# Four normalisations moved from VectorE to GpSimd, and the work behind the attention rearranged, in an adaLN transformer block on one core

## The chip, the core and the metric

The kernel runs on one core of a Trainium2 chip. The metric is the time of one execution on the device in microseconds (us): the median of three runs of the kernel before is 1099.7 us, the lowest 1097.02 and the highest 1099.82. The engines are TensorE (PE in the profile, with PEld for its weight loads), VectorE (DVE), ScalarE (ACT), GpSimd (POOL) and SyncE (SP), which only issues DMAs here. Each engine works through its own list of instructions in order, and semaphores make one list wait for another.

## What is computed

x holds 32 batches of 256 tokens with 128 features. Per batch there are four normalisations over the features, here called a, b, c and d:

```python
h = _layernorm(x) * (1 + ca) + sa                 # a
q = softmax(h @ Wq, -1); k = softmax(h @ Wk, -2); v = h @ Wv
x = x + ga * ((q @ (k.T @ v * scale) / 128) @ Wo + bo)
h = _layernorm(x) * (1 + cb) + sb                 # b
xn = _ln(h, ln1_g, ln1_b)                         # c
# 16 heads of 8: scores, softmax, context
x3 = h + ctx @ Wo + bo
xt = _ln(x3, ln2_g, ln2_b)                        # d
probs = softmax(xt @ gate_w)                      # 8 experts, the best one is taken
moe = best expert's gelu MLP(xt) * max(probs)
rm = shared gelu MLP(xt); coef = softmax(xt @ coef_w + coef_b)
out = x + gb * (x3 + moe * coef[0] + rm * coef[1])
```

## The kernel before

**Attention.** A pipeline of 39 iterations t, unrolled (`drive`), each cut into 16 slots. In an iteration eight stages work on eight different batches: LOAD (batch t), FRONT (t-1: the linear attention), NORM (t-2), SPREAD, MAX, EXP (the heads' scores, one head per slot), BACK (t-6) and ROUTE. The tables `JOBS` and `STEPS` (L74 to 86) give each job of a stage its slot; every engine's function walks the slots and issues what its tables say, so the slot sets the order in each engine's list. All jobs that pass through PSUM share two work banks in turns.

A normalisation has three parts. VectorE takes the statistics (`moments`, L1150: bn_stats and bn_aggr for two tiles of 128 tokens). GpSimd makes 1/sqrt(var + eps) (`rstd`, L1492). VectorE then computes (x - mean) * rstd, one tensor_scalar of 128x128 per tile (`normalise`, L1158). The PE transposes the result: xn of norm_a at slot 0 of the next iteration (job x_T, `front`, L684), xc of norm_c at slot 12 (h_T, L727) and xm of norm_d at slot 13 (moe_in_T, L763). norm_b is only multiplied and shifted by GpSimd (L1602). The normalisations stand at slots 14 (a), 3 (b), 8 (c) and 11 (d).

GpSimd's list in an iteration is, by slots: the split of the second half of the maxima (before slot 0), rstd_b and h2b (0), part of the split of q and k (1, L1556), norm_b's factors (3), a scatter of one tile's tokens to the sorted buffer by indirect DMA (4, L1585), rstd_c (6), the split of the first half of the maxima (8), rstd_d, x3 times the gate and the addition into res (9, L1618 to 1623), another scatter (10), the copy of xm into keep (11, L1626), rstd_a (12), y_lin times its gate and the addition into res (14, L1594, 1596), the copy of xmT into moe_in_T (14, L1629) and a part of the split of q and k (15, L1553). The scatters run from t=11 on.

**Behind the attention.** The shared expert's MLP runs on all tokens in 16 groups of four tiles (`shared_up`, `shared_down`). Six groups (`FILL`) are put among and behind the last iterations (`fill_turn`, `fill_rest`); ScalarE copies their raw output into moe_in_T (`raw_out`, L929). Then 71 tiles of sorted tokens go through their experts (`drive_tiles`, L399: eight tiles unrolled, a loop of 14 turns with four tiles each, the rest unrolled). Per tile the PE does four up matmuls, a transpose and four down matmuls; VectorE copies the expert's weights into a ring (`stage_weights`, L1379) and adds the bias to the output (`moe_out`, L1394); GpSimd scatters the rows. Ahead of this loop VectorE computes the gate softmax over all tiles (L1417 to 1433), with ScalarE's exponential between its steps (L1058). In tiles 4 to 7 ScalarE's queue loads the gates gb of eight batches each (L1084).

At the end the other ten groups of the shared MLP run, SP reads the experts' rows back (`fin`, L591), GpSimd scales them by the gate weights (L1655), and VectorE finishes group after group in `output_order` (L1443): bias, factor, plus fin, times gb, plus res. A group that is not filled early is emptied from its PSUM bank by the first of these steps, and the PE waits for that bank two groups later.

Of the kernel before, what the change touches and what calls it, by code (L numbers as in the profile page):

```python
# [55 lines left out]
NB = 4  # L56
# [40 lines left out]
FILL = 6  # L97
FILL_AT = {(37, 0): 1, (37, 3): 1, (37, 7): 1, (37, 8): 4, (37, 13): 1, (37, 15): 1, (38, 7): 2}
# [57 lines left out]
def adaln_block(nc, x_d, c_d, wmod_d, wqkv_lin_d, wo_lin_d, bo_lin_d, vec_d, wqkv_d, bqk_d, bv_d, wo_d, bo_d,  # L156
                wlog_d, blog_d, w1_d, b1_d, w2_d, b2_d, out_d):
    with ExitStack() as ctx:
# [113 lines left out]
        xm = take([TPB, D])  # L272
        xmT = take([S])
        rows_in = xm[0:NVEC, 0, :]
# [48 lines left out]
        def sems(names):  # L323
# [11 lines left out]
         o_rec_ready, h2b_ready, x3_scaled, res_ready, kept) = sems(  # L335
             "x_loaded ga_loaded modb_loaded gb_loaded max_full max_done exp_full exp_done pv_done q_max_ready "
             "k_max_ready recips y_scaled x1_ready h_scaled h2_ready qk_split split_stored qk_spread oT_ready "
             "o_rec_ready h2b_ready x3_scaled res_ready kept")
# [11 lines left out]
         stage_ready, moe_up_full, moe_gelu_done, moe_y_full, moe_y_taken, slot_copied, meta_taken, gb_all_loaded,  # L350
         fin_scaled, out_stored) = sems(
             "route_step before_ready tables pads_ready pads_cast soft_step soft_exp experts_loaded up_full "
             "gelu_done down_full down_taken shared_step shared_added tile_T_full tile_T_ready weight_step "
             "stage_ready moe_up_full moe_gelu_done moe_y_full moe_y_taken slot_copied meta_taken gb_all_loaded "
             "fin_scaled out_stored")
        sorted_sem = [sem(f"sorted{n}") for n in range(2)]
        rows_in_loaded = [sem(f"rows_in_loaded{n}") for n in range(NB)]
        moe_scattered = [sem(f"moe_scattered{n}") for n in range(NB)]
        fin_loaded = [sem(f"fin_loaded{n}") for n in range(GROUPS // 2)]
# [79 lines left out]

        def out_steps(i):  # L440

            order = output_order()
            return 3 * i + sum(g < FILL for g in order[:i + 1])
# [47 lines left out]
        def _(sp):  # L491
# [98 lines left out]
            tiles = 2 * GT  # L590
            for g in range(GROUPS // 2):  # L591
# [10 lines left out]
        def _(pe):  # L602
# [143 lines left out]
            def back(t, slot):  # L746
# [16 lines left out]
                if slot == SLOT["moe_in_T"]:  # L763
                    pe.wait_ge(norm_d, 2 * b + 2)
                    transpose_tiles(t, "moe_in_T", [xm[:, n, :] for n in range(TPB)])
                if slot == SLOT["logits"]:
                    w = open_bank(t, "logits")
                    taken(pe, t, "moe_in_T")
                    for n in range(TPB):
                        last = pe.matmul(w[:, n * NL:(n + 1) * NL], xmT[:, n * P:(n + 1) * P], w_log[:],  # L770
# [18 lines left out]
            def shared_up(g, cs):  # L789

                for c in cs:
# [3 lines left out]
                    if g == 0 and c == 0:  # L795
                        pe.wait_ge(kept, 2 * FILL * GB)
# [110 lines left out]
        def _(act):  # L907
# [131 lines left out]
            def back(t, slot):  # L1039
# [13 lines left out]
            for unit in fill_rest():  # L1053
# [3 lines left out]

            act.wait_ge(soft_step, 4)  # L1058
            act.activation(logit[:].rearrange("p t n -> p (t n)"), logit[:].rearrange("p t n -> p (t n)"), ACT.Exp
                           ).then_inc(soft_exp, 1)  # L1060
# [20 lines left out]
            def moe_step(k, n):  # L1081
                if isinstance(k, int) and k == 1:
                    batches = B // NB
                    act.dma_start(gb_all[:, n * batches:(n + 1) * batches, :],  # L1084
                                  mod_dram[n * batches:(n + 1) * batches, 3, :].unsqueeze(0)
                                  .to_broadcast([P, batches, D])).then_inc(gb_all_loaded, 16)
# [617 lines left out]
```

## Time and profile before

| | |
|---|---|
| median of three runs | 1099.7 us (1097.02 to 1099.82) |
| the profiled execution | 1098.6 us |
| its span in the trace | 1096.8 us |
| mean granted TensorE clock | 0.936 |
| busy: PE, DVE, ACT, POOL | 962.4, 813.8, 667.7, 614.5 us |
| attention, to the last exponentials | about 0 to 810 us |
| shared groups put ahead, then 71 expert tiles | about 810 to 1009 us |
| ten shared groups and the output | about 1009 to 1097 us |

Busy time counts an instruction from start to end; PE's instructions are pipelined, so two of them can overlap. In lists in order of time each row has the start, the time until the last of the merged instructions ends, the engine, the line, the operation, output and input with their shapes and the number of instructions merged. A bracket gives the idle time of the engine just ahead of the row and the instruction that ended it.

### The profile page before, as it was taken

The page shows a single profiled execution, that of the slowest core. Times are in us where ns is not written, and L with a number is a line of the kernel's source. Part 1 is how long each engine was busy: PE and PEld are TensorE (multiplying, and loading weights), DVE is VectorE, ACT ScalarE, POOL GpSimd, SP SyncE. Part 2 cuts the span into 40 slices and gives each one's busy share as a digit, 9 for nine tenths or more (in the row PEclk, how much of TensorE's full clock was granted, in tenths as well). Part 3 has the DMA queues.
Part 4 walks back from the last instruction along what each step waited for, and adds up shares of the span by engine and source line. Part 5 has one row for each costly group of instructions (what it writes and reads, how often), then busy time and mean ns, then how long its engine had stood idle before and what let it go on. Part 6 is the DMA issues. An engine that isn't in the chain of part 4 may idle for free.

```text
span 1096.8 us, 25488 instructions
## 1 busy us (share of the span) xinstructions
PE 962.4 (88%) x7774; PEld 690.4 (63%) x7774; DVE 813.8 (74%) x2223; ACT 667.7 (61%) x1616; POOL 614.5 (56%) x1113
## 2 busy tenths in 40 slices
PE   3678899999889998999988999898889789999797
PEld 1455666666566665666656666565456689998575
DVE  3468888988879998898888999886534356664796
ACT  1227666766667767676666776665454567776332
POOL 0435555666666776676666677665365145454700
PEclk7559999999999999999999999999699899999999
DMA  3142333232333333332233333333042242221621
GB/s 86 51 118 82 88 96 96 82 86 82 95 94 106 89 86 98 108 99 86 82 94 96 104 94 85 91 86 92 22 143 83 63 99 67 65 74 53 181 68 58
DMA packets 103541, 96.77 MB, mean 88 GB/s; under 512 B 11013, under 2 KB 95255, under 8 KB 98823
## 3 DMA queue, kind: packets, MB, share of 16 engines
q1 hardware_dynamic: 93687, 83.23, 27.1%
q0 software_dynamic: 4576, 9.42, 2.5%
q10 hardware_dynamic: 5168, 2.75, 1.1%
q8 instruction: 57, 0.93, 0.4%
q14 instruction: 53, 0.43, 0.1%
HBM read 67.78 MB, written 26.71 MB: 86 GB/s over the span
## 4 chain that ended last, share of the span: by engine, by line
PE 61%; DVE 17%; ACT 7%; issue 6%; DMA 5%; SPq 2%; POOL 1%; DVEq 0%; ACTq 0%; POOLq 0%
PE bank L675 9%; PE bank L653 7%; DVE arena L1231 7%; PE bank L882 5%; PE bank L642 5%; PE bank L872 5%; PE bank L630 5%; PE bank L810 4%; DVE arena L1162 4%; PE bank L799 4%; PE bank L691 3%; PE bank L710 2%; PE bank L734 2%; ACT arena L1002 2%; ACT arena L949 2%
## 5 line engine op out<-in xcount | busy, mean ns | idle before, releaser
L949 ACT ACTIVATE arena<-bank 128x512 f32<-128x512 f32 x512 | 303.6, 601 | 177.1 <-PE bank L642 172.7
L1231 DVE TENSOR_REDUCE arena<-bank 128x2 f32<-128x512 f32 x512 | 341.7, 680 | 93.0 <-PE bank L653 87.1
L653 PE MATMUL bank<-big 72*128 72x256 bf16 x1024 | 204.2, 282 | 26.6 <-DVE arena L1231 15.2
L642 PE MATMUL bank<-big 75*128 75x256 bf16 x1024 | 198.5, 275 | 2.7 <-ACT arena L949 1.8
L653 PEld LDWEIGHTS bank<-big 72*128 72x128 bf16 x1024 | 82.8, 101 | 117.1 <-issue 46.3
L675 PE MATMUL bank<-arena 128*32 128x256 f32 x2048 | 146.7, 407 | 0.8 <-ACT arena L949 0.6
L1649 POOL DMA_INDIRECT moe_out<-arena x71 | 70.9, 998 | 92.8 <-DVE arena L1403 80.6
L642 PEld LDWEIGHTS bank<-big 75*128 75x128 bf16 x1024 | 99.9, 99 | 21.3 <-ACT arena L949 4.0
L630 PE MATMUL bank<-ident,arena 128*128 128x128 f32 x512 | 93.8, 286 | 20.7 <-DVE arena L1162 11.7
L1078 ACT ACTIVATE arena<-bank,arena 128x128 f32<-128x128 f32 x284 | 81.2, 369 | 36.4 <-PE bank L872 36.3
L926 ACT ACTIVATE arena<-bank,vecs_T 128x512 f32<-128x512 f32 x64 | 43.9, 688 | 74.5 <-PE bank L799 72.9
L675 PEld LDWEIGHTS bank<-arena 128*32 128x32 f32 x2048 | 56.0, 114 | 52.8 <-issue 28.0
L630 PEld LDWEIGHTS bank<-ident,arena 128*128 128x128 f32 x512 | 59.5, 145 | 38.9 <-issue 32.1
L1585 POOL DMA_INDIRECT sorted_tokens<-keep,slot_u x64 | 69.9, 1092 | 21.2 <-issue 11.0
L872 PE MATMUL bank<-arena 128*128 128x128 f32 x568 | 78.7, 283 | 2.2 <-ACT arena L1069 1.8
L882 PE MATMUL bank<-arena 128*128 128x128 f32 x568 | 75.5, 277 | 0.0
L872 PEld LDWEIGHTS bank<-arena 128*128 128x128 f32 x568 | 71.2, 197 | 3.8 <-ACT arena L1069 2.0
L810 PEld LDWEIGHTS bank<-w_shared,arena 128*128 128x128 f32 x512 | 60.6, 196 | 15.9 <-issue 10.8
L1495 POOL TENSOR_SCALAR rs_d<-mv_d 128x2 f32<-128x2 f32 x32 | 7.0, 220 | 113.1 <-DVE mv_d L1156 113.1
L882 PEld LDWEIGHTS bank<-arena 128*128 128x128 f32 x568 | 69.3, 193 | 0.1
L810 PE MATMUL bank<-w_shared,arena 128*128 128x128 f32 x512 | 61.8, 280 | 8.3 <-DVE arena L1452 6.7
L1383 DVE COPY arena<-big 128x1156 f32 x71 | 54.3, 764 | 11.2 <-issue 1.6
(197 smaller groups left out, 1900.6 us busy)
## 6 DMA issues: line engine op xcount, KB each, us to landing
big<-split_qk SPq DMA_DIRECT2D x192, 192.0 KB
split_qk<-arena SPq DMA_DIRECT2D x64, 192.0 KB, 2.3
arena<-sorted_tokens SPq DMA_DIRECT2D x71, 64.5 KB
res<-in_x SPq DMA_DIRECT2D x32, 128.0 KB, 2.5
arena<-mod_rows SPq DMA_DIRECT2D x64, 64.0 KB, 2.9
arena<-mod_rows SPq DMA_DIRECT2D x32, 128.0 KB, 3.1
big<-in_w SPq DMA_DIRECT2D x16, 256.0 KB, 5.1
big<-moe_out SPq DMA_DIRECT2D x8, 512.0 KB, 6.9
```

The lines of the kernel that those rows point to most:

```text
L630: last = pe.transpose(w[0:src.shape[1], n * P:(n + 1) * P], src, ident[:])
L642: last = pe.matmul(exp_bank[h % 2][:, k * S:(k + 1) * S], k_all[0:ALL_ROWS, buf, h, k * P:(k + 1) * P], q_all[0:ALL_ROWS, buf, h, :], star ...
L653: last = pe.matmul(max_bank[h % 2][:, q * S:(q + 1) * S], q_all[0:QK_ROWS, buf, h, q * P:(q + 1) * P], k_all[0:QK_ROWS, buf, h, :], start= ...
L675: last = pe.matmul(o_bank[h // HALF][32 * j:32 * j + 32, g * S:(g + 1) * S], va[:, buf, k, h * VW:h * VW + 32], probs[:, probs_slot(ring, ...
L810: last = pe.matmul(down_bank(g)[:, m * D:(m + 1) * D], hid[:, g % 2, c, m * P:(m + 1) * P], w_shared[:, FFN + c * P:FFN + (c + 1) * P], st ...
L872: last = pe.matmul(bank[2 + n][:, c * P:(c + 1) * P], staged[:, n, c * P:(c + 1) * P], tile_T[:, n, :], start=True, stop=True)
L882: last = pe.matmul(bank[6 + n % 2][:, 0:D], hid_moe[:, n, c, :], staged[:, n, FFN + c * P:FFN + (c + 1) * P], start=(c == 0), stop=(c == F ...
L949: act.activation(probs[:, probs_slot(r, slot), :], exp_bank[slot % 2][:], ACT.Exp, scale=ATT_SCALE).then_inc(exp_done, 1)
L1078: act.activation(hid_moe[:, n, c, :], bank[2 + n][:, c * P:(c + 1) * P], ACT.Gelu, bias=staged[:, n, WB1 + c:WB1 + c + 1]).then_inc(moe_ge ...
L1231: dve.tensor_reduce(neg_max[:, slot // HALF, :, slot % HALF], max_bank[slot % 2][:].rearrange("p (q k) -> p q k", q=TPB), AX.X, ALU.max, n ...
L1585: pool.indirect_dma_start(sorted_dram, bass.IndirectOffsetOnAxis(ap=slot_u[:, g % 2, i:i + 1], axis=0), keep[:, first * TPB + i, :], None) ...
L1649: pool.indirect_dma_start(moe_dram, bass.IndirectOffsetOnAxis(ap=meta_slot[:, n:n + 1], axis=0), y_out[:, n, :], None).then_inc(moe_scatte ...
```

## The change

The edit does two things. In the attention, `normalise` moves from VectorE's list to GpSimd's, at the same slots; norm_d writes straight into keep and ScalarE writes the transposed result straight into moe_in_T, so that the buffers xm and xmT and two copies of GpSimd go. Behind the attention, VectorE takes the softmax's maxima and differences in iterations 37 and 38 (`SOFT_AT`) and ScalarE the exponential among the shared groups; the loop over expert tiles is unrolled; the gates gb come in 16 loads of two batches; the six groups put ahead are finished by one VectorE step in each of the tiles 24 to 47 (`filled_out`); ScalarE scales the experts' rows, four instructions of 128x128 a group, between the gelus; and the groups at the end come in another order.

```diff
+SOFT_AT = {**{(37, 8 + k): (0, TILES - TPB, k) for k in range(4)},
+           **{(38, 8 + k): (TILES - TPB, TILES, k) for k in range(4)}}
+FILLED_FROM = 24
...
-        xm = take([TPB, D])
-        xmT = take([S])
-        rows_in = xm[0:NVEC, 0, :]
+        rows_in = x3[0:NVEC, 0, :]
...
         def drive_tiles(eng, run):
 
-            rounds = (MAX_TILES - NB) // NB
-            for j in range(2 * NB):
-                run(j // NB, j % NB)
-            with eng.Fori(2, rounds) as k:
-                for n in range(NB):
-                    run(k, n)
-            for j in range(rounds * NB, MAX_TILES + 2):
+            for j in range(MAX_TILES + 2):
                 run(j // NB, j % NB)
...
             filled, rest, out = list(range(FILL)), list(range(FILL, GROUPS)), []
-            out += filled[0:2]
-            filled = filled[2:]
             while filled or rest:
                 out += rest[0:1] + filled[0:1]
...
-                    transpose_tiles(t, "moe_in_T", [xm[:, n, :] for n in range(TPB)])
+                    transpose_tiles(t, "moe_in_T", [keep[:, b * TPB + n, 0:D] for n in range(TPB)])
...
-                    wait(act, kept, 2 * b)
-                    free(act.activation(xmT[:], bank_of("moe_in_T")[:, 0:S], ACT.Identity, bias=vec(LN2B),
+                    if b == 0:
+                        act.wait_ge(slots_stored, 16)
+                    free(act.activation(moe_in_T[:, b * S:(b + 1) * S], bank_of("moe_in_T")[:, 0:S], ACT.Identity, bias=vec(LN2B),
...
-            for unit in fill_rest():
+            for i, unit in enumerate(fill_rest()):
+                if i == 2:
+                    act.wait_ge(soft_step, 8)
+                    act.activation(logit[:].rearrange("p t n -> p (t n)"), logit[:].rearrange("p t n -> p (t n)"),
+                                   ACT.Exp).then_inc(soft_exp, 1)
                 fill_unit(*unit)
...
             def moe_step(k, n):
-                if isinstance(k, int) and k == 1:
-                    batches = B // NB
-                    act.dma_start(gb_all[:, n * batches:(n + 1) * batches, :],
...
+                g, odd = (NB * k + n - 8) // 2, (NB * k + n) % 2
+                if 0 <= g < GROUPS and not odd:
+                    act.dma_start(gb_all[:, g * GB:(g + 1) * GB, :],
...
+            def scale_experts(g):
+
+                act.wait_ge(fin_loaded[g // 2], 16)
+                act.wait_ge(soft_step, 14)
+                for n in range(g * GT, (g + 1) * GT):
+                    last = act.activation(fin[:, n, :], fin[:, n, :], ACT.Copy, scale=w_moe[:, n:n + 1])
+                last.then_inc(fin_scaled, 1)
+
+            order = output_order()
             act.wait_ge(moe_y_full, MAX_TILES)
-            for g in range(FILL, GROUPS):
-                shared_gelu(g, range(FC))
+            shared_gelu(FILL, range(FC))
+            for g in range(FILL + 1, GROUPS):
+                shared_gelu(g, range(2))
+                count = 2 if g - FILL <= FILL else 1
+                for n in order[:count]:
+                    scale_experts(n)
+                order = order[count:]
+                shared_gelu(g, range(2, FC))
+            for n in order:
+                scale_experts(n)
...
-            def normalise(dst, src, mv, rs, b, rstd, norm):
-
-                dve.wait_ge(rstd, 2 * b + 2)
...
+            def filled_out(g, k):
+
+                y = group_cols(g).rearrange("p (m d) -> p m d", d=D)
...
+                if k == 0:
+                    dve.wait_ge(down_taken, g + 1)
+                    ins = dve.tensor_tensor(y, y, over(w_shared[:, WB2:WCOLS], GT), ALU.add)
+                else:
+                    dve.wait_ge(filled_step, 4 * g + k)
+                if k == 1:
+                    ins = dve.tensor_tensor(y, y, rows_of(w_rm, g), ALU.mult)
...
                 stage_weights(k, n + 2, expert)
+                unit = NB * k + n - FILLED_FROM
+                if 0 <= unit < 4 * FILL:
+                    filled_out(unit // 4, unit % 4)
...
+            def normalise(dst, src, mv, rs, b, rstd, norm):
+
+                wait_apart(pool, rstd, 2 * b + 2)
+                for n in range(TPB):
+                    pool.tensor_scalar(dst(n), src(n), mv[:, n, 0:1], rs[:, n:n + 1], ALU.subtract, ALU.mult
+                                       ).then_inc(norm, 1)
...
+                    if active(t, LOAD) and slot == SLOT["norm_a"]:
+                        if active(t, FRONT):
+                            full(pool, t, "x_T")
+                        normalise(lambda n: xn[:, n:n + 1, :], lambda n: tile(res, t, n), mv_a, rs_a, t, rstd_a, norm_a)
...
                 if slot == SLOT["norm_d"]:
-                    wait_apart(pool, norm_d, 2 * b + 2)
-                    pool.tensor_copy(batch(keep, b), xm[:]).then_inc(kept, 1)
-                if slot == SLOT["keep_T"]:
-                    taken(pool, t, "moe_in_T", wait_apart)
-                    pool.tensor_copy(moe_in_T[:, bass.ds(b * S, S)], xmT[:]).then_inc(kept, 1)
+                    normalise(lambda n: tile(keep, b, n), lambda n: x3[:, n:n + 1, :], mv_d, rs_d, b, rstd_d, norm_d)
...
-            pool.wait_ge(soft_step, 10)
-            for g in output_order():
-                pool.wait_ge(fin_loaded[g // 2], 16)
```

## Rows read from the trace of the kernel before

**Rows 1.** Busy time by attention period: us, then PE, PEld, DVE, ACT, POOL, clock, DMA

```profile
122.04:144.21 22.17, 20.05 (x185) 13.81 (x184) 19.80 (x56) 15.63 (x38) 13.19 (x28) 1.00 0.27 77
...
606.14:628.39 22.25, 20.12 (x186) 13.82 (x184) 19.91 (x56) 15.72 (x38) 15.55 (x30) 1.00 0.31 92
...
697.66:721.51 23.85, 21.72 (x186) 14.73 (x184) 19.90 (x55) 15.72 (x38) 15.53 (x30) 0.93 0.30 81
```

**Rows 2.** Groups of instructions by line and shape: busy us, mean ns, idle before

```profile
L1162 DVE TENSOR_SCALAR arena<-arena,mv_d,rs_d 128x128 f32<-128x128 f32 x64 | 43.8, 724 | 2.6 <-POOL rs_d L1497 2.4
...
L1503 POOL CAST arena<-arena 128x16 bf16<-128x16 f32 x128 | 24.8, 194 | 11.5 <-DVE arena L1231 7.4
...
L1162 DVE TENSOR_SCALAR arena<-keep,mv_c,rs_c 128x128 f32<-128x128 f32 x64 | 18.8, 336 | 2.1 <-POOL rs_c L1497 2.1
...
L1014 ACT ACTIVATE arena<-bank 128x128 f32<-128x128 f32 x32 | 8.9, 278 | 12.3 <-PE bank L710 10.7
```

**Rows 3.** Waits of the whole span: us in total, times, longest us

```profile
PE bank L702 <- ACT arena L1007: 39.9, 32, 1.4
...
PE bank L810 <- DVE arena L1452: 6.7, 2, 5.7
...
PE bank L863 <- DMA arena<-sorted_tokens: 6.1, 5, 2.6
```

**Rows 4.** PE in order of time, from one attention period

```profile
607.64 0.38 PE L630 MATMUL bank<-ident,arena 128*128 128x128 f32 x2
...
608.60 0.61 PE L721 MATMUL bank<-arena 128*128 128x128 f32 x4
...
611.43 0.44 PE L630 MATMUL bank<-ident,arena 128*128 128x128 f32 x2
...
627.68 0.39 PE L653 MATMUL bank<-big 72*128 72x256 bf16 x2 [0.40 <-DVE arena L1231]
```

**Rows 5.** DVE in order of time, the same period

```profile
606.14 1.35 DVE L1162 TENSOR_SCALAR arena<-arena,mv_d,rs_d 128x128 f32<-128x128 f32 x2
...
609.85 0.60 DVE L1276 SCALAR_TENSOR_TENSOR arena<-bank,arena,b_lo 128x128 f32<-128x128 f32 x2
```

**Rows 6.** POOL in order of time, the same period

```profile
606.68 0.72 POOL L1623 TENSOR_TENSOR res<-res,arena 128x256 f32<-128x256 f32 x1
607.57 1.11 POOL L1585 DMA_INDIRECT sorted_tokens<-keep,slot_u  x1 [0.17 <-issue]
608.69 0.41 POOL L1626 COPY keep<-arena 128x256 f32<-128x256 f32 x1
...
611.37 0.73 POOL L1596 TENSOR_TENSOR res<-res,arena 128x256 f32<-128x256 f32 x1
612.04 0.40 POOL L1629 COPY moe_in_T<-arena 128x256 f32<-128x256 f32 x1
```

**Rows 7.** ACT in order of time, between the shared groups and the first tile

```profile
858.68 1.28 ACT L1059 ACT_TABLE_LOAD   x1
...
860.62 0.79 ACT L1069 ACTIVATE arena<-bank,vecs_T 128x128 f32<-128x128 f32 x2
```

**Rows 8.** PE in order of time, end of the tile loop and after it

```profile
986.50 1.06 PE L882 MATMUL bank<-arena 128*128 128x128 f32 x8
...
988.40 1.06 PE L882 MATMUL bank<-arena 128*128 128x128 f32 x8
...
990.43 1.06 PE L882 MATMUL bank<-arena 128*128 128x128 f32 x8
...
1017.79 3.79 PE L799 MATMUL bank<-moe_in_T,w_shared 128*128 128x512 f32 x8
```

**Rows 9.** DVE in order of time, one tile, and one 128x512 step

```profile
985.70 0.15 DVE L1402 COPY arena<-arena 128x1 uint32<-128x1 uint32 x1 [0.58 <-PE bank L882]
...
1022.35 0.69 DVE L1473 TENSOR_TENSOR res<-res,arena 128x512 f32<-128x512 f32 x1
```

**Rows 10.** POOL in order of time, its first scaling behind the tiles

```profile
1019.01 2.03 POOL L1659 TENSOR_TENSOR big<-big,arena 128x512 f32<-128x512 f32 x2 [7.14 <-DMA big<-moe_out]
```

More of the change, by code:

```diff
@@ L358, in adaln_block @@
         moe_scattered = [sem(f"moe_scattered{n}") for n in range(NB)]
+        gb_loaded_all = [sem(f"gb_all_loaded{n}") for n in range(GROUPS)]
         fin_loaded = [sem(f"fin_loaded{n}") for n in range(GROUPS // 2)]
@@ L589, in _ @@
                 sp.wait_ge(moe_scattered[n], 16 * ((MAX_TILES + NB - 1 - n) // NB))
-            tiles = 2 * GT
-            for g in range(GROUPS // 2):
+            tiles, order = 2 * GT, output_order()
+            for g in sorted(range(GROUPS // 2), key=lambda x: min(order.index(2 * x), order.index(2 * x + 1))):
                 sp.dma_start(fin[:, g * tiles:(g + 1) * tiles, :],
@@ L769, in back @@
                     for n in range(TPB):
-                        last = pe.matmul(w[:, n * NL:(n + 1) * NL], xmT[:, n * P:(n + 1) * P], w_log[:],
+                        last = pe.matmul(w[:, n * NL:(n + 1) * NL], moe_in_T[:, b * S + n * P:b * S + (n + 1) * P], w_log[:],
                                          start=True, stop=True)
@@ L1244, in iteration @@
                         moments(lambda n: tile(res, t, n), st_a, mv_a, t, stats_a, mean_a)
-                    if active(t, LOAD) and slot == SLOT["norm_a"]:
-                        if active(t, FRONT):
-                            full(dve, t, "x_T")
-                        normalise(xn, lambda n: tile(res, t, n), mv_a, rs_a, t, rstd_a, norm_a)
                     if t - 1 in ROUTE_AT:
@@ L1284, in norm @@
                     moments(lambda n: tile(res, b, n), st_b, mv_b, b, stats_b, mean_b)
-                if slot == SLOT["norm_b"]:
-                    normalise(h_norm, lambda n: tile(res, b, n), mv_b, rs_b, b, rstd_b, norm_b)
                 if slot == SLOT["stats_c"]:
@@ L1289, in norm @@
                     moments(lambda n: tile(keep, b, n), st_c, mv_c, b, stats_c, mean_c)
-                if slot == SLOT["norm_c"]:
-                    normalise(xc, lambda n: tile(keep, b, n), mv_c, rs_c, b, rstd_c, norm_c)
             def spread(t, slot, buf):
@@ L1323, in back @@
                     moments(lambda n: x3[:, n:n + 1, :], st_d, mv_d, b, stats_d, mean_d)
-                if slot == SLOT["norm_d"]:
-                    wait(dve, kept, 2 * b)
-                    normalise(xm, lambda n: x3[:, n:n + 1, :], mv_d, rs_d, b, rstd_d, norm_d)
                 if slot == SLOT["logits"]:
@@ new lines, in _ @@
+                rows = res[:, g * GT:(g + 1) * GT, :]
+                done = fin[:, g * GT:(g + 1) * GT, :]
+                if g >= FILL:
+                    dve.wait_ge(down_full, g + 1)
+                    if i:
+                        dve.wait_ge(shared_added, i)
+                    dve.tensor_tensor(y_shared[:], down_bank(g)[:].rearrange("p (m d) -> p m d", d=D),
+                                      over(w_shared[:, WB2:WCOLS], GT), ALU.add).then_inc(down_taken, 1)
+                    dve.wait_ge(down_taken, g + 1)
+                    dve.tensor_tensor(y_shared[:], y_shared[:], rows_of(w_rm, g), ALU.mult).then_inc(shared_step, 1)
+                    steps += 1
+                    dve.wait_ge(shared_step, steps)
+                    dve.wait_ge(fin_scaled, i + 1)
+                    dve.tensor_tensor(done, y_shared[:], done, ALU.add).then_inc(shared_step, 1)
+                    steps += 1
+                    dve.wait_ge(shared_step, steps)
@@ L1602, in norm @@
                 if slot == SLOT["norm_b"]:
+                    wait(pool, h2_ready, b)
+                    normalise(lambda n: h_norm[:, n:n + 1, :], lambda n: tile(res, b, n), mv_b, rs_b, b, rstd_b, norm_b)
                     wait_apart(pool, norm_b, 2 * b + 2)
@@ L1610, in norm @@
                     rstd(mv_c, rs_c, b, mean_c, rstd_c)
+                if slot == SLOT["norm_c"]:
+                    if b:
+                        full(pool, t - 1, "h_T")
+                    normalise(lambda n: xc[:, n:n + 1, :], lambda n: tile(keep, b, n), mv_c, rs_c, b, rstd_c, norm_c)
             def back(t, slot):
```

107 lines of the change are left out of this document (46 added, 61 removed).

## The prediction, made before the change was run

> **What bounds the kernel now.** I read the busy time by period first, then the groups and waits, then one period engine by engine, then the two stages behind the attention. From t=6 on, an iteration of the attention costs 22.25 us, and the PE is busy for 20.12 us of it at full clock [rows 1]. So the PE sets the pace, and it stands idle for 2.13 us. Ten of the 26 periods from 122.04 to 721.51 are about 1.6 us longer, with a mean granted clock of 0.93, as in the last of [rows 1]: in these the clock falls from 2.4 to 1.2 GHz for a while behind the period's longest PE wait. The normalisations are 4 x 2 instructions of VectorE (DVE) per batch, 0.34 us undisturbed and 0.72 beside POOL's own steps [rows 2]. Little of that is on the path. The PE's longest wait, up to 1.4 us in every batch, is for ScalarE's k_exp [rows 3]; a DVE that is less busy does not shorten it, since ScalarE comes to it only when a score matmul has ended. The second, 0.40 us, is for a maximum of DVE (L1231) that stands behind stats_d [rows 4], and stats_d stays on DVE. So relief of DVE can give back at most some 0.4 us per period.
>
> What matters is the deadline of two of the four normalisations. The PE reaches the transposes of moe_in_T at 607.64 and of x_T at 611.43 without a wait [rows 4]; DVE ends norm_d at 606.14 + 1.35 = 607.49 [rows 5], 0.15 ahead. There is no slack, and the PE works in order.
>
> **The change part by part, attention.** norm_d now stands in POOL's queue at slot 11, behind what POOL does at slots 9 and 10: h2b = x3 x gate, res += h2b, and one indirect scatter (in t=11 to about 35). POOL runs those until 607.57 + 1.11 = 608.68, and its next instruction, today's copy into keep, begins at 608.69 [rows 6]. Today DVE normalises beside exactly this work; after the change it comes after it.
>
> The trace has no tensor_scalar of 128x128 on POOL. From below it is bounded by the cast of 128x16, 0.19 us [rows 2], which is nearly all fixed cost; from above by half of the two-input 128x256 (0.73, [rows 6]) plus half the fixed cost, 0.46. One input and one output is nearest to POOL's copy of 128x256, 0.41 [rows 6]: half of it plus half of 0.19 is 0.30, which I take. Its scalars come from two columns, a reason for not going lower.
>
> moe_in_T: 608.69 + 2 x 0.30 + 0.15 (the hand-over to the PE, as DVE's now) = 609.44, against 607.64: the PE waits **1.80 us** (1.58 to 2.12). All later PE work of the period moves with it.
>
> x_T: norm_a stands at slot 14 behind POOL's y_lin x gate and res += y_lin. These need DVE's L1276, which needs the PE's lin_out. Counted from lin_out: L721 starts at 608.60 and takes 0.61 [rows 4], then L1276 can start at 609.24 (today it waits for DVE until 609.85, [rows 5]) and takes 0.60: 609.84. Today POOL's second step starts 0.92 after L1276's end (610.45 to 611.37) and the instruction behind it 0.67 later [rows 6]; then 2 x 0.30 and 0.15: 612.18. The PE is at x_T at 611.43 on the same count, so it waits **0.75 us** (0.53 to 1.07).
>
> norm_b and norm_c cost nothing: norm_b feeds POOL's own next steps, and the xc transposes come only at slot 12, four slots behind norm_c. They lengthen POOL's queue by 1.2 us, and POOL has some 6 us idle in a period (15.55 busy of 22.25, [rows 1]); were that gone, h2_ready and the next part of q and k would be late next. The two copies that go (keep and moe_in_T, 0.8 us) were behind the deadlines and give only POOL time. ScalarE's one new wait (the cleared rows, at b=0) is long met.
>
> Per period with both waits: 1.80 + 0.75 = 2.55. There are 21 of them (t=11 to 31): 53.6 us. In t=6 to 10 there is no scatter; POOL is free 0.67 after 606.68, so norm_d ends for the PE at 608.10, a wait of 0.46, with x_T 1.21: 5 x 1.21 = 6.0. t=32 has only norm_d: 1.8. In t=33 to 36 ScalarE's exponentials pace the PE, so between 0 and 1.8 each, I take the middle: 3.6. At the start x_T counts in about two of the first iterations, the others waiting for longer chains: 1.5. t=37 is covered by the shared-expert matmuls. **Sum +66.5** (54 to 84).
>
> **Behind the attention.** The exponential and its table leave ScalarE's way between the last shared group and the first tile, 858.68 to 860.62 [rows 7]; the tile still waits for its own transposes, so I take -1.5 of the 1.9. The table loads move into ScalarE's waits for the PE among the shared groups; without that cover they would cost 3.3 (two loads of 1.28 and the exponential). The early maxima and subtractions lie in DVE's idle time of t=37 and 38. The PE's five waits for token rows, 6.1 us [rows 3], come right after the four large gate loads; in 16 small pieces I take them all away: -6.1 (0 to -9, as the clock falls behind them too). ScalarE's queue issues twelve DMAs more, one in two tiles. The unrolled loop saves a turn, 2.03 against 1.89 us from tile to tile [rows 8], 14 times: -2.0. Against that, DVE gets one 128x512 step (0.69 and about 0.04 to issue) in each of 24 tiles, where it has 0.58 idle [rows 9]: 0.15 over, +3.6 (0 to 4). Queued behind it stands the next tile's output and staging, for which the PE waits.
>
> At the end the PE waits 6.7 us for DVE to empty banks [rows 3]; that goes, as filled groups no longer hold DVE's list. In its place ScalarE scales two groups ahead of a gelu: expert rows land at 1019.0 [rows 10], plus 8 x 0.28 [rows 2] plus a gelu of 0.69 and 0.14 is 1022.0, and the PE wants it half way through 1017.79 + 3.79, at 1019.7 [rows 8]: 2.3. Net -4.4. **Sum -10.4** (-20 to -5).
>
> 1098.6 + 66.5 - 10.4 = 1154.7 for the profiled execution; the median of the runs is 1.1 above it: **1156 us**.
>
> The Trainium skill, GPSIMD Engine Reference, section 4.1 Engine selection, speaks against such a move: elementwise work belongs on VectorE, GpSimd being about twice as slow on two inputs and about level on one. By the twofold of DVE's undisturbed 0.336 a step would take 0.67, the waits 2.54 and 1.49, and the estimate by that page is 31 us more, 1187. The copy's row speaks for the level case.
>
> **The rivals.** (1) The clock. Each new wait of 1.8 us follows within 2.5 us of the 0.40 one, so the PE stands still for more of that stretch than it does at k_exp. If the clock falls behind it too, a period costs 1.6 more, less up to 0.75 that the x_T wait then takes up: 21 x 0.85 to 1.6, 18 to 34, about 1182. For it: ten of 26 periods fall already. Against: sixteen do not, and a changed period could also spare some (10 x 1.6 = -16). The Trainium skill, TensorE: Matmul & The Clock Gate, Part 1, says that the slow level is the default and activity lifts it; by that rule more waiting means more slow stretches, and the trace agrees in that the 0.93 stands in periods with a wait.
>
> (2) Other side: POOL delivers both in time. Decisive is norm_d at 607.49; POOL would have to be 1.8 us earlier, which needs the scatter and the two gate steps out of its way. Then DVE's relief gives up to 0.40 in 26 periods, 10.4, and the rest -10.4: 1079. Against it: today's copy on POOL waits for the scatter's end in the row, although its input is long ready. Even at a price of nothing per normalisation POOL is 1.2 late.
>
> (3) DVE sets the tile pace: if the extra step costs its whole 0.73 in 24 tiles, 17.5 in place of 3.6: 1170.
>
> **Chances.** Forecast 0.62, (1) 0.20, (3) 0.05, (2) 0.10; 0.03 for waits of half the size and gains at their bound, near no change. Within 0.3% is what measurement can't tell from the same. Faster 0.10, same 0.03, slower 0.87. The ends of the terms: 1099.7 + 54 - 20 - 16 = 1118 and 1099.7 + 84 - 5 + 34 = 1213; the range from 1112 to 1190 leaves out (2) and the upper part of (1).
>
> **What would show it.** Right: POOL tensor_scalars of about 0.30; PE waits before L630 for POOL in keep and in xn, near 1.8 and 0.75; periods near 24.8; DVE's L1231 hardly waited for more than now; no long row waits near 875 us. Wrong: periods at 22 or below, POOL's norm_d ending before the scatter, or the PE waiting at the same transposes for anything else.

## The result, and the profile after

The kernel after takes 1268.9 us (1266.7 to 1275.8, four runs) against 1098.5 (1097.0 to 1099.8) for the kernel before: a ratio of 1.156, with an interval of 1.152 to 1.161. The forecast was 1156 us: right in its sign, but 113 us too low, and the measured time lies outside the forecast's range of 1112 to 1190. Here and below a time is the median of a kernel's executions, while ratios and intervals leave out an execution that lies over 1.5% above the fastest of its kernel. The profiled execution of the kernel after took 1275.8 us, its span is 1274.1 us, and the mean granted clock went from 0.936 to 0.849.

Busy time by stage, of before and then of after: columns as in [rows 1]. The four stretches are the attention from the first norm_d to the first shared group, the groups put ahead, the tiles, and the ten groups at the end.

```profile
122.04:810.50 688.46, 617.82 (x5456) 414.66 (x5455) 576.67 (x1588) 460.83 (x1064) 453.03 (x900) 0.96 0.30 88
810.50:858.92 48.42, 45.99 (x271) 32.09 (x268) 15.66 (x49) 22.00 (x35) 22.28 (x34) 1.00 0.42 126
858.92:1008.61 149.69, 141.41 (x1207) 138.67 (x1208) 84.49 (x286) 109.54 (x358) 68.19 (x69) 0.98 0.28 74
1008.61:1096.80 88.19, 74.34 (x402) 50.50 (x400) 64.92 (x82) 27.50 (x40) 25.16 (x19) 0.96 0.35 98
```

```profile
131.47:998.48 867.01, 720.34 (x5439) 475.97 (x5436) 487.13 (x1362) 471.79 (x1062) 605.21 (x1062) 0.82 0.24 70
998.48:1049.10 50.62, 47.55 (x271) 32.53 (x268) 18.50 (x62) 25.28 (x37) 22.28 (x29) 0.97 0.38 113
1049.10:1192.72 143.62, 138.02 (x1207) 135.17 (x1208) 93.99 (x299) 106.26 (x355) 67.47 (x69) 1.00 0.28 79
1192.72:1274.10 81.38, 72.55 (x402) 49.35 (x400) 42.70 (x64) 46.17 (x104) 2.75 (x3) 0.98 0.40 106
```

The spans differ by 177.3 us. The start, up to the first of these rows, is 9.4 us longer, the attention 178.6, the groups put ahead 2.2; the tiles are 6.1 and the end 6.8 us shorter. So nearly the whole loss is in the attention and its start. There PE's busy time went up by 102.5 us with the same work (5439 recorded instructions against 5456, at 0.82 against 0.96 of the clock), and its idle time by 76.0 (from 70.6 to 146.7). The larger part is not waiting: it is matmuls at a lower clock.

Two periods, as in [rows 1], each from the start of a norm_d to that of the next:

```profile
131.47:156.51 25.04, 20.08 (x186) 13.86 (x184) 16.58 (x48) 15.82 (x37) 18.77 (x34) 1.00 0.26 77
...
652.08:682.57 30.49, 25.85 (x184) 17.16 (x184) 16.68 (x46) 16.29 (x37) 21.05 (x35) 0.78 0.25 71
```

The steady periods, with a scatter ahead of norm_d, are 29.0 to 30.8 us long against 22.25. The first period shown, still without that scatter, keeps full clock and is 25.04. The price of a normalisation on POOL, from the groups by shape (busy us, mean ns):

```profile
L1521 POOL TENSOR_SCALAR keep<-arena,mv_d,rs_d 128x128 f32<-128x128 f32 x64 | 50.7, 796 | 1.5
L1521 POOL TENSOR_SCALAR arena<-res,mv_a,rs_a 128x128 f32<-128x128 f32 x64 | 50.6, 799 | 0.1
```

It is 0.80 us, between 0.78 and 0.83 in all 256 of them, where the forecast took 0.30 and had 0.46 as its upper bound [rows 2, 6]. Waits of the whole span (total, times, longest):

```profile
PE bank L619 <- POOL keep L1521: 71.8, 32, 3.4
PE bank L691 <- ACT arena L994: 43.0, 32, 1.4
PE bank L619 <- POOL arena L1521: 37.2, 18, 10.9
```

The wait for norm_d is there in every batch; that for norm_a only 18 times, with a long one of the start among them; k_exp's (L691) is close to what it was [rows 3]. POOL in order of time, as in [rows 6]:

```profile
649.19 0.74 POOL L1654 TENSOR_TENSOR arena<-arena 128x256 f32<-128x256 f32 x1
650.01 0.73 POOL L1657 TENSOR_TENSOR res<-res,arena 128x256 f32<-128x256 f32 x1
650.91 1.11 POOL L1613 DMA_INDIRECT sorted_tokens<-keep,slot_u  x1 [0.17 <-issue]
652.08 1.59 POOL L1521 TENSOR_SCALAR keep<-arena,mv_d,rs_d 128x128 f32<-128x128 f32 x2
...
658.35 1.58 POOL L1521 TENSOR_SCALAR arena<-res,mv_a,rs_a 128x128 f32<-128x128 f32 x2
```

norm_d stands behind the two gate steps and the scatter, as the forecast had it. PE in the same period:

```profile
653.72 0.69 PE L619 MATMUL bank<-ident,keep 128*128 128x128 f32 x2 [2.60 <-POOL keep L1521]
654.19 0.64 PE L642 MATMUL bank<-big 72*128 72x256 bf16 x2
...
659.98 0.69 PE L619 MATMUL bank<-ident,arena 128*128 128x128 f32 x2
660.60 1.94 PE L664 MATMUL bank<-arena 128*32 128x256 f32 x16
...
663.75 0.38 PE L642 MATMUL bank<-big 72*128 72x256 bf16 x2
...
671.78 0.41 PE L691 MATMUL bank<-ident,arena 128*128 128x128 f32 x2 [1.38 <-ACT arena L994]
...
674.85 1.94 PE L664 MATMUL bank<-arena 128*32 128x256 f32 x16
```

Behind the stand-still of 2.60 us a score pair takes 0.64 in place of 0.38 and the sixteen L664 matmuls 1.94 in place of 1.07: half clock (1.2 GHz), for ten microseconds, until 663.75. A second, shorter fall, about 3 us, stands behind the wait for k_exp; the kernel before has that one too, in ten of its 26 periods. The transposes of x_T at 659.98 lie in this stretch and have no wait: at half speed the PE comes to them just as POOL ends norm_a, 658.35 + 1.58.

### The profile page after: what moved, and what is told of

The parts are those of the page before. It is cut to its first block, busy times and chain, and to the rows that moved or that the text cites. A ratio compares the mean times of both kernels' runs of the same rounds, so it can differ in the third digit from the quotient of the medians.

```text
span 1274.1 us, 24602 instructions
## 1 busy us (share of the span) xinstructions
PE 1063.3 (83%) x7774; PEld 747.2 (59%) x7774; DVE 703.7 (55%) x1976; ACT 698.4 (55%) x1680; POOL 769.7 (60%) x1289
## 4 chain that ended last, share of the span: by engine, by line
PE 55%; POOL 17%; DVE 9%; issue 6%; ACT 5%; DMA 5%; SPq 2%; DVEq 1%; POOLq 0%; ACTq 0%
PE bank L664 10%; PE bank L642 7%; PE bank L619 5%; PE bank L631 5%; PE bank L797 4%; POOL keep L1521 4%; PE bank L786 4%; DVE arena L1245 3%; PE bank L869 3%; DMA arena<-sorted_tokens 2%; PE bank L859 2%; PE bank L680 2%; POOL sorted_tokens L1613 2%; POOL arena L1521 2%; PE bank L723 2%
## 5 line engine op out<-in xcount | busy, mean ns | idle before, releaser
L1245 DVE TENSOR_REDUCE arena<-bank 128x2 f32<-128x512 f32 x512 | 347.1, 685 | 313.1 <-PE bank L642 308.4
L642 PE MATMUL bank<-big 72*128 72x256 bf16 x1024 | 225.1, 307 | 15.5 <-DVE arena L1245 12.4
L631 PE MATMUL bank<-big 75*128 75x256 bf16 x1024 | 220.6, 301 | 1.6 <-ACT arena L936 1.5
L664 PE MATMUL bank<-arena 128*32 128x256 f32 x2048 | 180.4, 483 | 0.4 <-ACT arena L936 0.4
L642 PEld LDWEIGHTS bank<-big 72*128 72x128 bf16 x1024 | 92.9, 109 | 115.9 <-issue 61.9
L631 PEld LDWEIGHTS bank<-big 75*128 75x128 bf16 x1024 | 110.7, 109 | 29.9 <-issue 3.5
L1679 POOL DMA_INDIRECT moe_out<-arena x71 | 70.2, 989 | 87.8 <-DVE arena L1408 84.7
L619 PE MATMUL bank<-ident,arena 128*128 128x128 f32 x448 | 86.6, 302 | 42.6 <-POOL arena L1521 37.2
L664 PEld LDWEIGHTS bank<-arena 128*32 128x32 f32 x2048 | 62.8, 129 | 68.0 <-issue 51.6
L619 PE MATMUL bank<-ident,keep 128*128 128x128 f32 x64 | 19.0, 393 | 71.8 <-POOL keep L1521 71.8
L786 PE MATMUL bank<-moe_in_T,w_shared 128*128 128x512 f32 x128 | 62.2, 616 | 1.7 <-ACT arena L913 1.7
```

Of the source, the lines that this page charges most:

```text
L619: last = pe.transpose(w[0:src.shape[1], n * P:(n + 1) * P], src, ident[:])
L631: last = pe.matmul(exp_bank[h % 2][:, k * S:(k + 1) * S], k_all[0:ALL_ROWS, buf, h, k * P:(k + 1) * P], q_all[0:ALL_ROWS, buf, h, :], star ...
L642: last = pe.matmul(max_bank[h % 2][:, q * S:(q + 1) * S], q_all[0:QK_ROWS, buf, h, q * P:(q + 1) * P], k_all[0:QK_ROWS, buf, h, :], start= ...
L664: last = pe.matmul(o_bank[h // HALF][32 * j:32 * j + 32, g * S:(g + 1) * S], va[:, buf, k, h * VW:h * VW + 32], probs[:, probs_slot(ring, ...
L786: pe.matmul(up_bank(g, c)[:], w_shared[:, c * P:(c + 1) * P], group_cols(g), start=True, stop=True).then_inc(up_full, 1)
L1245: dve.tensor_reduce(neg_max[:, slot // HALF, :, slot % HALF], max_bank[slot % 2][:].rearrange("p (q k) -> p q k", q=TPB), AX.X, ALU.max, n ...
```

## The experiments

The theory tested is that at the price of 0.80 the PE waits so long that the clock falls in nearly every period, and that this fall is the larger part of the loss; each expectation words it, and its rivals, for its own run. Ratios are to the kernel before.

**1. All four normalisations back on VectorE**, the rest of the change kept.

```diff
-pool normalise: a, b, c, d
+dve normalise: a, b, c, d    # dve.tensor_scalar, same slots, same outputs
```

> All four normalisations stand on VectorE again (they write keep, xn, h_norm and xc directly); everything else of the change stays. Theory (the whole loss is in the attention and comes from where the normalisations run): the PE's waits for POOL go, the mean clock between the first period and the first shared group is back at 0.96 or above, and the gain behind the attention is left: 1098.5 - 10.7 = about 1088 us, 1078 to 1092. Rival (part of the loss belongs to something else in the change, such as the keep copy that went or the early softmax): above 1100.

Measured: 1077.9 us, ratio 0.984 (0.981 to 0.988), at the lower edge of what was expected. The attention takes 688.15 us at a clock of 0.96, as before; the tiles take 141.22 and the end 80.92 against 149.69 and 88.19. The rival falls: all the loss hangs on where the normalisations run.

**2. norm_a and norm_d on 16 of 128 columns.**

```diff
-pool.tensor_scalar(dst(n), src(n), ...)
+pool.tensor_scalar(dst(n)[:, :, 0:cols], src(n)[:, :, 0:cols], ...)   # cols = 16 for a and d
```

> norm_a and norm_d stay on POOL but write only 16 of their 128 columns, so that one should take about 0.23 + 14 x 0.0045 = 0.29 us, the price that the forecast took; 112 columns of both are left out. Rival (only the price was wrong): PE waits of 1.8 and 0.75 us per period, clock held, 1156 us. Theory (a wait of 1.8 us makes the clock fall as one of 2.6 does, and the fall is the larger part): PE busy per period stays at 23 us or more, clock 0.78 to 0.88, periods near 29, 1220 to 1250 us.

Measured: 1179.1 us, ratio 1.076 (1.072 to 1.080). The expectation of the price was a miss: a pair took 0.85, so one 0.43, a little over half of 0.80 for an eighth of the columns. norm_d's waits are 48.7 us in all (30 times, up to 2.4), and the attention's clock is 0.89. That is less than the theory's figure and more than the rival's, and neither was tested at the price it was made for; run 12 does that.

**3. PE kept busy ahead of norm_d.**

```diff
 if slot == SLOT["moe_in_T"]:
+    w = open_bank(t, "moe_in_T")
+    for _ in range(8):
+        pe.matmul(w[:, 0:S], w_ao[:], w_qkv[:, 0:S], start=True, stop=True)
     pe.wait_ge(norm_d, 2 * b + 2)
```

> The kernel after, with 8 added matmuls of 128x256 (about 0.26 us each at full clock, 2.1 together) in the PE's list just ahead of its wait for norm_d; they write into the bank that the transposes then overwrite. Theory (the stand-still of 2.6 us makes the clock fall, and the fall costs about 5 us per period): the clock in the attention rises to 0.93 or more, periods of 25 to 27 us (22.25 + 2.6 + up to 1.75 for x_T), in all 1130 to 1185 us. Rival (the clock falls for another reason, such as the load of the whole chip or a fixed share): no faster than 1269, clock still about 0.82. Rival (the waits themselves are the loss): no faster than 1269 either, since the added work shortens no wait.

Measured: 1233.4 us, ratio 1.128 (1.122 to 1.133): 36 us faster than after, well short of the theory's figure. Two reasons stand in the trace. The eight matmuls take 3.45 to 3.62 us (0.43 to 0.45 each, not 0.26), longer than the wait. And norm_a's wait is back, now at full clock. In ten of the 26 periods the clock falls, in sixteen it holds at 1.00, though the wait is the same. One period of each kind, the one that holds first:

```profile
619.26 0.44 PE L619 MATMUL bank<-ident,arena 128*128 128x128 f32 x2 [1.73 <-POOL arena L1524]
619.62 1.07 PE L664 MATMUL bank<-arena 128*32 128x256 f32 x16
...
646.32 0.69 PE L619 MATMUL bank<-ident,arena 128*128 128x128 f32 x2 [1.73 <-POOL arena L1524]
646.93 1.94 PE L664 MATMUL bank<-arena 128*32 128x256 f32 x16
```

What decides between the two no run here shows.

**4. The price of nine forms on POOL.**

```diff
+probe(lambda o: pool.tensor_scalar(o[:, 0:D], one, a, b, ALU.subtract, ALU.mult))      # and eight more forms
```

> The kernel after, with nine forms of elementwise instruction on POOL, four of each, run twice: once behind the last tile, beside VectorE's work on the shared groups, and once when VectorE has ended. If the price of 0.80 us is the instruction's own, the form with two column scalars takes 0.80 in both places; if VectorE's work beside it makes it dear, it takes 0.3 to 0.5 in the second. If the column scalars make it dear, the form with two constants takes 0.3 to 0.4; if it is the two operations, the forms with one operation take about half. The copy of 128x128 should take about 0.30 as the forecast worked out from that of 128x256.

One execution, 1303.9 us with the added work. POOL in order of time when VectorE has ended; four instructions a row, each row a form (two column scalars, two constants, one column, one constant, copy, two inputs, then two column scalars on 256 and on 16 columns, copy of 256):

```profile
1273.47 3.24 POOL L1698 TENSOR_SCALAR arena<-arena 128x128 f32<-128x128 f32 x4 [48.40 <-DVE res L1492]
1276.79 2.59 POOL L1699 TENSOR_SCALAR arena<-arena 128x128 f32<-128x128 f32 x4
1279.49 2.46 POOL L1700 TENSOR_SCALAR arena<-arena 128x128 f32<-128x128 f32 x4
1282.04 2.13 POOL L1701 TENSOR_SCALAR arena<-arena 128x128 f32<-128x128 f32 x4
1284.24 1.12 POOL L1702 COPY arena<-arena 128x128 f32<-128x128 f32 x4
1285.44 1.81 POOL L1703 TENSOR_TENSOR arena<-arena 128x128 f32<-128x128 f32 x4
1287.36 4.95 POOL L1704 TENSOR_SCALAR arena<-arena 128x256 f32<-128x256 f32 x4
1292.41 1.76 POOL L1705 TENSOR_SCALAR arena<-arena 128x16 f32<-128x16 f32 x4
1294.24 1.54 POOL L1706 COPY arena<-arena 128x256 f32<-128x256 f32 x4
```

Per instruction: 0.81, 0.65, 0.62, 0.53, 0.28, 0.45, 1.24, 0.44, 0.39. The price is the instruction's own: 0.81 with VectorE at rest, 0.78 to 0.83 all through the kernel after. The earlier series does not add to that, as VectorE stood idle from 1195.2 to 1204.1 while the first form ran:

```profile
1198.50 3.25 POOL L1698 TENSOR_SCALAR arena<-arena 128x128 f32<-128x128 f32 x4
...
1222.00 3.06 POOL L1706 COPY arena<-arena 128x256 f32<-128x256 f32 x4
```

Its forms that did run beside VectorE's two-input steps were dearer: one column 3.04, 256 columns 6.32, the copy of 256 3.06, each for four. The copy of 128x128 is as the forecast worked it out; what failed is the step from the copy to a tensor_scalar. One operation with a constant nearly doubles the copy, and the second operation and the column scalars add the rest; the column scalars alone are not the cause, since two constants take 0.65. Even the two-input form, at 0.45 level with the forecast's upper bound of 0.46, is cheaper than the one-input tensor_scalar.

**5. No stand-still at any of the three waits.** As run 3, with other counts.

```diff
+5 matmuls ahead of pe.wait_ge(norm_d, ...)
+3 matmuls ahead of pe.wait_ge(norm_a, ...)
+2 matmuls ahead of the qk_T transposes (the wait for k_exp)
```

> The kernel after with added matmuls of 128x256 (0.43 us each) ahead of all three waits of a period, each a little shorter than the wait: 5 ahead of norm_d's (2.2 of 2.6 us), 3 ahead of norm_a's (1.3 of 1.75), 2 ahead of k_exp's (0.9 of 1.38). Theory (the clock falls behind a stand-still, whichever wait it is; with the first filled alone it fell behind the next): clock 0.97 or more through the attention, periods of 22.25 + 2.6 + 1.75 = 26.6 us, first shared group at about 810 + 26 x 4.35 + 9 = 932, in all about 1204 us (1180 to 1215). Rival (the clock falls for another reason): clock still at 0.93 or below and 1225 us or more.

Measured: 1181.1 us, ratio 1.079 (1.070 to 1.088). Busy time of the attention and of one period, and two rows of the waits:

```profile
133.37:903.88 770.51, 713.94 (x5995) 502.34 (x5993) 482.93 (x1359) 461.29 (x1061) 601.43 (x1055) 1.00 0.27 78
...
607.50:633.92 26.42, 24.58 (x204) 17.42 (x204) 16.59 (x46) 15.82 (x37) 21.04 (x36) 1.00 0.27 82
```

```profile
PE bank L619 <- POOL arena L1529: 14.5, 23, 2.8
PE bank L619 <- POOL keep L1529: 12.4, 24, 1.0
```

The clock is 1.00, the period 26.42 where 26.6 was expected. POOL delivers no earlier than in the kernel after, the PE does more work, and the kernel is 87.8 us faster. That is what the falls of the clock cost, those behind k_exp included, which the kernel before has too in ten of 26 periods. The rival (another reason for the low clock) falls. The time is 23 us below the 1204 worked out, mostly because that sum adds to the attention of before, whose 26 periods take 599.5 us and not 26 x 22.25 = 578.5; the falls in ten of them are gone here.

**6 and 7. One of the two back on VectorE.** The edit of run 1, for d alone and for a alone.

> norm_d alone is on VectorE again; a, b and c stay on POOL. Only norm_a's wait is left, 1.75 us by the sum of the forecast with the measured price of 0.80. Theory (the clock falls behind a wait of that length as well): periods near 22.25 + 1.75 + 3 = 27, in all 1180 to 1215 us. Rival (only norm_d's longer wait makes it fall): periods of 24, about 1078 + 26 x 1.75 + 9 = 1130 us.

> norm_a alone is on VectorE again; b, c and d stay on POOL. Only norm_d's wait of 2.6 to 2.8 us is left. If the two waits add (each with its own fall of the clock), this one and the run with norm_d back lose together what the change lost, 191 us over the 1078 of all four on VectorE. If one fall of the clock hides the other wait, as the missing x_T waits of the kernel after suggest, each loses by itself clearly more than its share: this one 130 to 185, so 1208 to 1263 us, and the two together more than 230.

Measured: 1199.8 us, ratio 1.096 (1.089 to 1.104), with norm_d back; 1210.9, ratio 1.103 (1.090 to 1.115), with norm_a back. Against run 1 at 0.984 they lose 0.112 and 0.118 of the time before, 123 and 130 us; together 253, where the change with both lost 0.172, or 189. The attention's clock is 0.88 and 0.87. Either wait alone brings falls of the clock, and with both, part of the one wait hides in what the other costs. But not every stand-still is followed by a fall: in run 7 periods of 30.56 us at 0.78 and of 26.04 at 0.93 alternate, all with the same wait of 2.58 for norm_d. In one of the latter the PE goes on at full clock:

```profile
614.44 0.44 PE L619 MATMUL bank<-ident,keep 128*128 128x128 f32 x2 [2.59 <-POOL keep L1532]
```

The score pair behind it takes 0.38.

**8. Only norm_b and norm_c on POOL.** The edit of run 1, for a and d.

> norm_b and norm_c alone are on POOL; a and d are on VectorE. The forecast had them cost nothing: 1078 us as with all four on VectorE (1070 to 1086), possibly a few us less as VectorE is relieved (its wait at L1231 of before, 0.40 us per period, lies behind stats_d and not behind these). Rival (POOL's list, 3.2 us longer with 0.80 each, brings h2_ready and the next q and k late, or norm_a's rs_a): 1090 to 1150 us.

Measured: 1072.3 us, ratio 0.980 (0.972 to 0.988). Not measurably different from run 1; the rival falls. A period is 22.26 us with POOL 18.03 busy in it.

**9. norm_d earlier in POOL's list, norm_a on VectorE.**

```diff
 rstd(mv_d, rs_d, b, mean_d, rstd_d)
+normalise(... norm_d)          # was at slot 11, behind h2b, res += and the scatter
 pool.tensor_tensor(h2b[:], x3[:], mod_gb[:]..., ALU.mult)
```

> norm_a on VectorE; b, c and d on POOL, and norm_d stands right behind rs_d in POOL's list, ahead of x3 x gate, res += and the scatter; compare the run with norm_a back, where it stands behind them. Theory (the place in the list makes the wait, not the price): norm_d ends some 0.2 us ahead of the PE, no wait for it. What is late next: rs_a, 1.6 us later on POOL, so norm_a on VectorE ends about 0.9 us after the PE comes to x_T. If a wait of 0.9 leaves the clock alone: 1078 + 26 x 0.9 = 1100 us; if it falls: up to 1170. Rival (at 0.80 us each POOL cannot hold the deadline from any place): a wait of 1 us or more for norm_d, 1200 us or more.

Measured: 1129.0 us, ratio 1.030 (1.025 to 1.035), by the ratios some 80 us below run 7, and some 50 above run 1. In the waits of the PE:

```profile
PE bank L691 <- ACT arena L994: 43.3, 32, 1.7
PE bank L619 <- DVE arena L1167: 40.9, 22, 9.5
PE bank L619 <- DVE route_key L1208: 12.9, 6, 2.4
```

The PE waits for norm_d on POOL in five of 26 periods, 0.2 to 0.4 us. The place in the list made that wait, at the full price of 0.80. What is late next is norm_a on VectorE, which waits for rs_a on POOL, now behind norm_d's 1.6 us:

```profile
599.18 1.48 DVE L1167 TENSOR_SCALAR arena<-res,mv_a,rs_a 128x128 f32<-128x128 f32 x2 [1.96 <-POOL rs_a L1526]
```

```profile
600.71 0.44 PE L619 MATMUL bank<-ident,arena 128*128 128x128 f32 x2 [1.52 <-DVE arena L1167]
```

The PE's wait for it is 1.5 us in the period read, more than the 0.9 worked out, and up to 2.4 where a routing step of VectorE comes between (the third row of the waits); the clock of the attention is 0.95.

**10. As run 8, with two matmuls ahead of k_exp's wait.** The third line of run 5's edit.

> norm_b and norm_c alone on POOL as in the fastest run so far, and 2 added matmuls of 128x256 (0.43 us each) ahead of the PE's wait for k_exp (1.38 us). Theory (the falls of the clock that are left in the attention stand behind that wait): the mean clock of the attention goes from 0.98 to 0.99 or more, 1058 to 1068 us. Rival (the falls left stand elsewhere, at the start and where ScalarE's exponentials pace the PE): 1070 to 1076 us; if the fillers themselves delay the transposes, slower than that.

Measured: 1068.0 us, ratio 0.971 (0.968 to 0.974). The clock of the attention is 0.99 in place of 0.98. It is the fastest of the kernels here, faster than before and after; its interval touches that of run 8, so the share of the two matmuls is not settled. In the trace of run 8 all 26 periods up to t=31 are already at 1.00, with the wait for k_exp unfilled (up to 1.4 us in each); what is left of low clock stands behind them, from t=33 on, in both runs. That is where the rival had it.

**11. As run 8, with four large gate loads.**

```diff
-act.dma_start(gb_all[:, g * GB:(g + 1) * GB, :], ...)                      # sixteen, tiles 8 to 38
+act.dma_start(gb_all[:, n * batches:(n + 1) * batches, :], ...)            # four, tiles 4 to 7
```

> norm_b and norm_c alone on POOL as before, and the gate rows loaded in four large pieces in tiles 4 to 7, as the kernel before does, in place of sixteen small ones. If the forecast's term holds (the PE's waits for token rows come from the large loads), the run is 4 to 6 us slower than with sixteen, 1076 to 1079 us, with a row wait of 1 to 2.6 us behind these tiles. Rival (the row waits come from elsewhere): no difference, 1072 us.

Measured: 1081.8 us, ratio 0.984 (0.980 to 0.987). Busy time of the tiles, here and in run 8:

```profile
853.70:1004.28 150.58, 137.99 (x1208) 135.21 (x1208) 93.65 (x299) 106.42 (x355) 68.20 (x69) 1.00 0.28 75
```

```profile
848.52:989.11 140.59, 137.04 (x1207) 135.10 (x1208) 93.82 (x299) 106.11 (x355) 68.10 (x69) 1.00 0.28 80
```

The tiles take 10.0 us longer. The PE's waits for token rows there:

```profile
PE bank L850 <- DMA arena<-sorted_tokens: 11.5, 11, 3.1
```

In run 8 they are 1.6 us in all. The large loads are the cause of the difference. Its size rests on one trace of each kernel: in the whole times the two intervals overlap, and the ratios lie 4 us apart.

**12. The forecast's own price.** norm_a and norm_d as plain copies.

```diff
-pool.tensor_scalar(dst(n), src(n), mv[:, n, 0:1], rs[:, n:n + 1], ALU.subtract, ALU.mult)
+pool.tensor_copy(dst(n), src(n))       # a and d only
```

> The kernel after with norm_a and norm_d as plain copies of 128x128 on POOL (0.28 us each in the run on the price), in the same places and with the same waits; subtraction and scaling of these two are left out. So the price is the 0.30 that the forecast took. If the price was all that was wrong: PE waits of 1.8 and 0.75 us, clock held, 1156 us. Theory (a wait of 1.6 to 1.8 us is enough for the clock to fall in a part of the periods, as in the run with 16 columns, 1179 us at 0.43): norm_d's wait some 1.5 us, clock 0.89 to 0.93, 1150 to 1172 us, of which 20 or more belong to the clock. A result below 1145 would say that the waits hide behind each other at full clock.

Measured: 1139.8 us, ratio 1.043 (1.035 to 1.051). Waits, and two neighbouring periods:

```profile
PE bank L619 <- POOL keep L1521: 40.1, 26, 2.1
PE bank L619 <- POOL arena L1521: 25.4, 21, 9.7
```

```profile
572.98:601.12 28.14, 24.59 (x184) 16.44 (x185) 16.64 (x46) 16.04 (x37) 18.95 (x36) 0.82 0.26 77
601.12:625.71 24.59, 20.08 (x184) 13.88 (x184) 17.23 (x51) 15.80 (x37) 20.68 (x45) 1.00 0.29 87
```

At 0.29 us a copy the second period, with 24.59, is close to the 24.8 of the forecast, and the first shows what falls of the clock add. It falls in some periods only: PE's busy time in the attention is 628.4 us, 10.6 more than before, and of the kernel's 39 us of gain over run 2 the price explains less than half (2 waits x 26 periods x 0.28 = 14.6). It came out below the expected 1150 to 1172, and below the 1145 under which the expectation had the waits hide behind each other at full clock. They do not: in the second period both are there, 1.49 for norm_d and 0.63 for norm_a, a little less than the 1.80 and 0.75 of the forecast. Up to the first shared group the run is 55.8 us longer than before, where the forecast had +66.5; from there on it is 16.8 shorter, where it had -10.4.

## Why the prediction was wrong, by its own steps

- **What bounds the kernel: held.** The PE sets the pace, norm_d and norm_a had no slack, and norm_d comes to stand behind the gate steps and the scatter. Run 9 shows the place in the list to be the cause of that wait.
- **The price of the tensor_scalar: this step failed.** 0.30, with 0.46 as the upper bound, from a copy and from half of a two-input instruction. Measured 0.80. The bound rested on the idea that one input can't cost more than two; run 4 shows that it can. By its own formula with 0.80, norm_d's wait is 1.80 + 1.00 = 2.80 (measured 2.60) and x_T's 1.75 (1.73 in run 3), and the sum would have been some 1212 us: 4.55 x 21 = 95.6, with 5 x 3.2 for t=6 to 10, 2.8, 5.6 and 3.5 for the rest it is 123.5, on 1098.6 - 10.4. That is outside the range given, and still 57 below the measured time. With the price as taken, run 12, the time was 1139.8, within the range.
- **That the clock holds: failed with it.** This was rival (1), with 0.20 and a price of 18 to 34 us from the falls behind k_exp, 1.6 us each [rows 1]. Its mechanism came true in nearly every period with a scatter, and the falls of the period read cost 5.7 (25.85 - 20.12), in all 102.5 of PE's busy time, 87.8 by run 5. The price was taken from the short fall behind k_exp; the fall behind norm_d lasts ten microseconds and comes on top of it. That the periods at 0.93 contain a wait spoke neither for nor against: the sixteen at 1.00 contain the same wait for k_exp. The Trainium skill, TensorE: Matmul & The Clock Gate, Part 1, has the slow level as the default and activity as what lifts it; runs 5 and 3 agree, 1.00 with all waits filled, 0.95 in the attention with one.
- **x_T: right at full clock, hidden otherwise.** The wait of run 3 is there, but in after the slow PE mostly takes its place.
- **norm_b and norm_c cost nothing: held** (run 8), also at 0.80.
- **The start, 1.5: too small**, 9.4.
- **Behind the attention, -10.4: right in sum for after** (2.2 - 6.1 - 6.8 = -10.7), not in its terms. The gate loads are worth 10.0 in the tiles by the trace of run 11, not 6.1; the end -6.8, not -4.4. The +3.6 for the extra VectorE step is not there: where no row is late, tiles 24 to 47 follow each other in 1.89 to 1.91 us, so rival (3) falls as well. The +2.2 of the groups put ahead is their first matmuls, for some 2.5 us at a clock that was still at 0.50; run 1 has 48.42 there, as before, and gains 15.7 behind the attention in its profiled execution.
- **Rival (2)**, POOL in time, did not come: norm_d is late in every batch.
- **The rule weighed there**, the Trainium skill, GPSIMD Engine Reference, section 4.1: about twice VectorE's time for two inputs, about level for one. The twofold gave 0.67, nearer to the 0.80 than the copy's row. The level case does not hold for this one-input instruction: 0.80 against VectorE's 0.336 [rows 2] is a factor of 2.4, and the measurement decides.

## What to carry to other kernels

A price for an instruction that the trace does not show is bounded by rows of the same operation with the same kind of scalars; a copy on the same engine is no stand-in, and half of a two-input row is no upper bound. Where the bounding engine is the PE and runs without slack, a new wait can cost twice: the stand-still, and the matmuls behind it at half clock, which here was the larger half; a sum of waits alone is then too low. Ask of each moved instruction what stands ahead of it in its new list: b and c moved at no cost; d behind the gate steps and the scatter cost 130 us; d ahead of them was in time, but made rs_a late behind it and still cost some 50 us (run 9 against run 1). A place in a list is priced with what comes to stand behind it, too.

## What the runs showed of the hardware that was not expected

- On POOL, with VectorE at rest, a tensor_scalar of 128x128 with two column scalars takes 0.81 us, with two constants 0.65, with one constant 0.53, a copy 0.28, a two-input step 0.45; 16 columns still take 0.44.
- The copy of 128x256 took 0.39 alone (1.54 for four) and 0.77 beside VectorE's two-input steps of 128x512 (3.06 for four); the tensor_scalar with two columns on 256 columns went from 1.24 to 1.58.
- Added matmuls whose result is thrown away made the kernel 87.8 us faster, as the PE then stayed at 2.4 GHz; with one of two waits filled, ten of 26 periods still held a fall.
- The same stand-still is followed by a fall of the clock in some periods and not in others: 1.73 us in run 3, 2.58 in run 7.
